# Preparation phase of a decoder layer: value arrays stored in longer rows, and four mask buffers instead of two

### What is the reference?

```python
q, k, v = heads(x @ Wq + bq), heads(x @ Wk + bk), heads(x @ Wv + bv)
attn = softmax(q @ k.T / sqrt(hd) + alibi_bidirectional_bias)       # self attention
x = layernorm(x + (attn @ v) @ Wf + bf)
scores = where(mask == 0, -1e9, heads(x) @ heads(ctx).T / sqrt(hd)) # cross attention, no projections
x = layernorm(x + softmax(scores) @ heads(ctx))
up, gate = act_qdq(x @ lpbq(w_up).T), act_qdq(x @ lpbq(w_gate).T)   # feed-forward
x = layernorm(x + act_qdq(act_qdq(gate * sig(gate)) * up) @ lpbq(w_down).T)
```

### Which lines change?

Value arrays: `v65` and `u65` hold both groups of a batch (eight tiles of 128 tokens instead of four), and are stored once for every two groups, with rows of 8 x 65 x 2 = 1040 bytes instead of 4 x 65 x 2 = 520 bytes. The bytes stored are the same. Mask tiles: each of the three tiles of a mask piece (the int32 input, the bfloat16 form, the float16 form) has four buffers instead of two, so that a buffer is written again one group later, and the input is loaded four tiles ahead instead of two. The room for the new buffers, and for the weight tiles `gh` and `gl`, is that of the float32 projection weights `w32`, which are no longer used once they are split; three waits on `wsplit` guard this. The last group loads four mask tiles that nothing uses, where it loaded two.

```diff
-        v65 = sb("v65", [P, H, TG, VW], F16)
+        v65 = sb("v65", [P, H, 2 * TG, VW], F16)
...
-        u65 = sb("u65", [P, H, TG, VW], F16)
-
-        m32 = [sb(f"m32_{j}", [P, S], I32) for j in range(2)]
-        mb = [sb(f"mb_tile{j}", [P, S], BF16) for j in range(2)]
-        nq = [sb(f"nq_tile{j}", [P, S], F16) for j in range(2)]
+        u65 = sb("u65", [P, H, 2 * TG, VW], F16)
+
+        flat = lambda t, dt: t[:].rearrange("p k n -> p (k n)").bitcast(dt)
+        m32 = [sb(f"m32_{j}", [P, S], I32)[:] for j in range(2)] + [flat(w32[1], I32)[:, j * S:(j + 1) * S] for j in range(2)]
+        mb = [sb(f"mb_tile{j}", [P, S], BF16)[:] for j in range(2)] + [flat(w32[2], BF16)[:, j * S:(j + 1) * S] for j in range(2)]
+        nq = [sb(f"nq_tile{j}", [P, S], F16)[:] for j in range(2)] + [flat(w32[2], F16)[:, j * S:(j + 1) * S] for j in range(2, 4)]
...
-        gh = [sb(f"g_hi{j}", [P, KT, P], F16) for j in range(NW)]
-        gl = [sb(f"g_lo{j}", [P, KT, P], F16) for j in range(NW)]
+        halves = w32[0][:].bitcast(F16).rearrange("p k (r q) -> p (k r) q", q=P)
+        gh = [halves[:, j * KT:(j + 1) * KT, :] for j in range(NW)]
+        gl = [halves[:, (NW + j) * KT:(NW + j + 1) * KT, :] for j in range(NW)]
...
# SyncE
-                def rows(dram, i, v):
-
-                    return dram[ds(i * H, H), :, v * TG:(v + 1) * TG, :].rearrange("h p t w -> p h (t w)")
+                def rows(dram, i):
+
+                    return dram[ds(i * H, H)].rearrange("h p t w -> p h (t w)")
...
+                sp.wait_ge(wsplit, 2)
+                for j in range(2, TG):
+                    load_mask(j, j)
...
-                            if kind == "o" and n == NO - 1:
+                            if kind == "o" and n == NO - 1 and v == 1:
                                 sp.wait_ge(l_done, g * NO + NO + 4)
-                                sp.dma_start(rows(v_dram, i, v), v65[:].rearrange("p h t w -> p h (t w)")).then_inc(v_out, 16)
+                                sp.dma_start(rows(v_dram, i), v65[:].rearrange("p h t w -> p h (t w)")).then_inc(v_out, 16)
                             if kind == "u" and n == TG - 1:
                                 sp.wait_ge(ul_done, g * TG + TG)
-                                sp.dma_start(rows(v2_dram, i, v), u65[:].rearrange("p h t w -> p h (t w)")).then_inc(u_out, 16)
+                                if v == 1:
+                                    sp.dma_start(rows(v2_dram, i), u65[:].rearrange("p h t w -> p h (t w)")).then_inc(u_out, 16)
...
                             if kind == "m":
-                                t, j = g * TG + n, n % 2
+                                t = g * TG + n
                                 sp.wait_ge(m_made, t * 2 + 2)
-                                load_mask(t + 2, j)
-                                sp.dma_start(mb_dram[ds(t * P, P), :], mb[j][:]).then_inc(mb_out[j], 16)
+                                load_mask(t + TG, n)
+                                sp.dma_start(mb_dram[ds(t * P, P), :], mb[n]).then_inc(mb_out[n], 16)
...
# VectorE
                 def mask_inputs(g, v, n):
-                    j = n % 2
-                    dve.wait_ge(m_in[j], g * 32 + (n // 2 * 16 + 16))
-                    dve.wait_ge(mb_out[j], g * 32 + n // 2 * 16)
-                    dve.wait_ge(m_turned, g * TG + max(n - 1, 0))
-                    nc.vector.tensor_scalar(mb[j][:], m32[j][:], 0.0, -BIG * BIG, ALU.is_equal, ALU.mult).then_inc(m_made, 1)
-                    nc.vector.tensor_scalar(nq[j][:], m32[j][:], 0.0, -BIG, ALU.is_equal, ALU.mult).then_inc(m_made, 1)
+                    if n == 0:
+                        dve.wait_ge(wsplit, 3)
+                    dve.wait_ge(m_in[n], g * 16 + 16)
+                    dve.wait_ge(mb_out[n], g * 16)
+                    dve.wait_ge(m_turned, g * TG)
+                    nc.vector.tensor_scalar(mb[n], m32[n], 0.0, -BIG * BIG, ALU.is_equal, ALU.mult).then_inc(m_made, 1)
+                    nc.vector.tensor_scalar(nq[n], m32[n], 0.0, -BIG, ALU.is_equal, ALU.mult).then_inc(m_made, 1)
```

More of the change, by code:

```diff
@@ L201, in preparation_phase @@
         c_out, u_out = sem("c_out"), sem("u_out")
-        m_in, mb_out, nk_out = [sem(f"m_in{j}") for j in range(2)], [sem(f"mb_out{j}") for j in range(2)], sem("nk_out")
+        m_in, mb_out, nk_out = [sem(f"m_in{j}") for j in range(TG)], [sem(f"mb_out{j}") for j in range(TG)], sem("nk_out")
         m_made, m_turned, m_copied = sem("m_made"), sem("m_turned"), sem("m_copied")
@@ L227, in load_mask @@
                 def load_mask(t, j):
-                    sp.dma_start(m32[j][:], mask[ds(t % (B * ST) * P, P), :]).then_inc(m_in[j], 16)
+                    sp.dma_start(m32[j], mask[ds(t % (B * ST) * P, P), :]).then_inc(m_in[j], 16)
                 def load_weight(i, k):
@@ L296, in _ @@
                                     sp.dma_start(w_dram[j][ds(i * 3 + (k // 3 * FT + k % 3), 1)].rearrange("o p n -> (o p) n"),
-                                                 src[k % NW][:].rearrange("p k q -> p (k q)")).then_inc(g_out[k % NW], 16)
+                                                 src[k % NW].rearrange("p k q -> p (k q)")).then_inc(g_out[k % NW], 16)
                 sp.wait_ge(q_out, 32 * NG)
@@ L300, in _ @@
                 sp.wait_ge(c_out, 32 * NG)
-                for s in (v_out, u_out, nk_out):
-                    sp.wait_ge(s, 16 * NG)
+                sp.wait_ge(nk_out, 16 * NG)
+                for s in (v_out, u_out):
+                    sp.wait_ge(s, 16 * (NG // 2))
+                for n in range(TG):
+                    sp.wait_ge(mb_out[n], 16 * NG)
+                    sp.wait_ge(m_in[n], 16 * (NG + 1))
                 for v in range(2):
-                    sp.wait_ge(mb_out[v], 16 * 2 * NG)
-                    sp.wait_ge(m_in[v], 16 * (2 * NG + 1))
                     sp.wait_ge(x_in[v], 16 * (NG // 2 + 1))
@@ L346, in _ @@
                                 for k in range(ST):
-                                    mm = nc.tensor.transpose(mask_t[:, k, :], nq[n % 2][:, k * P:(k + 1) * P], c["idh"][:])
+                                    mm = nc.tensor.transpose(mask_t[:, k, :], nq[n][:, k * P:(k + 1) * P], c["idh"][:])
                                 mm.then_inc(m_turned, 1)
@@ L370, in _ @@
                 act.wait_ge(b_in, 16 * 10)
+                act.wait_ge(wsplit, 1)
                 with act.Fori(0, NG // 2) as i:
@@ L384, in _ @@
                                 act.wait_ge(c_in[v], i * 16 + 16)
-                                if n == 0:
-                                    act.wait_ge(u_out, g * 16)
-                                nc.scalar.copy(u65[:, :, n, 0:HD], by_head(cs[v][:, n])).then_inc(uh_done, 1)
+                                if n == 0 and v == 0:
+                                    act.wait_ge(u_out, i * 16)
+                                nc.scalar.copy(u65[:, :, v * TG + n, 0:HD], by_head(cs[v][:, n])).then_inc(uh_done, 1)
                             if kind == "c":
@@ L402, in _ @@
                                 act.wait_ge(g_out[k % NW], i * 96 + k // 3 * 32)
-                                nc.scalar.mul(gh[k % NW][:], w_t[:], FSCALE).then_inc(g_hi, 1)
+                                nc.scalar.mul(gh[k % NW], w_t[:], FSCALE).then_inc(g_hi, 1)
             @block.vector
@@ L416, in split_projection @@
                     nc.vector.tensor_scalar(src[:], src[:], WSCALE, None, ALU.mult).then_inc(one, 1)
-                    dve.wait_ge(one, 2 * TG + j * 5 + 1)
+                    dve.wait_ge(one, 4 * TG + j * 5 + 1)
                     order = lambda t, k: t[:, k, :].rearrange("p (n r e) -> p r n e", r=2, e=HD)
@@ L422, in split_projection @@
                     for k in range(KT):
-                        dve.wait_ge(one, 2 * TG + j * 5 + 2 + k)
+                        dve.wait_ge(one, 4 * TG + j * 5 + 2 + k)
                         mm = nc.vector.tensor_tensor(order(wl[j], k), given(k), order(wh[j], k), ALU.subtract)
@@ L444, in mask_inputs @@
                 def mask_inputs(g, v, n):
-                    j = n % 2
-                    dve.wait_ge(m_in[j], g * 32 + (n // 2 * 16 + 16))
-                    dve.wait_ge(mb_out[j], g * 32 + n // 2 * 16)
-                    dve.wait_ge(m_turned, g * TG + max(n - 1, 0))
-                    nc.vector.tensor_scalar(mb[j][:], m32[j][:], 0.0, -BIG * BIG, ALU.is_equal, ALU.mult).then_inc(m_made, 1)
-                    nc.vector.tensor_scalar(nq[j][:], m32[j][:], 0.0, -BIG, ALU.is_equal, ALU.mult).then_inc(m_made, 1)
+                    if n == 0:
[5 more added lines that the diff above has]
+                    nc.vector.tensor_scalar(nq[n], m32[n], 0.0, -BIG, ALU.is_equal, ALU.mult).then_inc(m_made, 1)
                 for t in (v65, u65):
-                    for tt in range(TG):
+                    for tt in range(2 * TG):
                         nc.vector.memset(t[:, :, tt, HD:HD + 1], 1.0).then_inc(one, 1)
@@ L484, in _ @@
```

(15 more changed lines are left out.)

### What does the profiler show before the change?

One profiled execution on the slowest core, in us unless ns is written; L12 is line 12 of the kernel. 1 busy time (PEld: TensorE's weight loads), 2 busy tenths in 40 slices (PEclk: granted clock), 3 DMA queues, 4 the chain that ended last, 5 costly groups with the idle time before them and its releaser, 6 DMA issues. The chain is left out here.

```text
span 3298.2 us, 79323 instructions
## 1 busy us (share of the span) xinstructions
PE 2655.0 (80%) x24114; PEld 1432.6 (43%) x24114; DVE 2426.0 (74%) x4633; ACT 1751.6 (53%) x3234; POOL 2008.6 (61%) x1479
## 2 busy tenths in 40 slices
PE   6888748888886969999999999904998899301999
PEld 3444325555553525555555555502444333100444
DVE  7778757777774777888888888765433899785776
ACT  2433327777775526666666666601332666585333
POOL 2334369999997309999999999943000566441000
PEclk9999969999998979999999999956999999755999
DMA  7999934444445651131131221176333677587332
GB/s 242 298 304 289 308 101 130 136 131 129 131 140 179 231 189 36 46 96 51 43 98 45 66 81 48 48 270 207 137 119 146 205 249 244 184 307 303 122 121 83
DMA packets 339452, 518.73 MB, mean 157 GB/s; under 512 B 36165, under 2 KB 169029, under 8 KB 339354
## 3 DMA queue, kind: packets, MB, share of 16 engines
q1 hardware_dynamic: 331066, 499.72, 47.4%
q0 software_dynamic: 2752, 9.44, 0.9%
q10 hardware_dynamic: 5536, 8.40, 0.7%
HBM read 278.56 MB, written 202.67 MB: 146 GB/s over the span
## 5 line engine op out<-in xcount | busy, mean ns | idle before, releaser
L1085 POOL TENSOR_TENSOR cross_plo<-cross_p 128x1024 f16<-128x1024 f32 x448 | 906.4, 2056 | 73.8 <-ACT cross_p L923 69.7
L923 ACT ACTIVATE cross_p<-cross_st 128x512 f32<-128x512 f32 x1024 | 556.1, 595 | 289.3 <-PE cross_st L857 289.3
L998 DVE CUSTOM_DVE_ANT_0 cross_junk<-cross_sc,cross_mb 128x1024 bf16<-128x1024 f32 x512 | 619.3, 1220 | 110.1 <-PE cross_sc L818 98.3
L1085 POOL TENSOR_TENSOR self_plo<-self_p 128x1024 f16<-128x1024 f32 (+7 forms) x512 | 576.7, 1161 | 20.4 <-ACT self_p L923 20.1
L923 ACT ACTIVATE self_p<-self_st,self_strip 128x512 f32<-128x512 f32 (+3 forms) x768 | 415.3, 582 | 149.1 <-PE self_st L855 118.2
L998 DVE CUSTOM_DVE_ANT_0 self_junk<-self_sc,self_strip 128x1024 bf16<-128x1024 f32 (+7 forms) x512 | 371.3, 753 | 141.9 <-PE self_sc L818 136.0
L852 PE MATMUL cross_st<-cross_qa,cross_ka 97*128 97x512 f16 x1024 | 390.6, 381 | 2.3 <-ACT cross_p L923 1.9
L857 PE MATMUL cross_st<-cross_nm,idbig 128*128 128x512 f16 x1024 | 390.0, 381 | 0.0
L818 PE MATMUL cross_sc<-cross_ka,cross_qa 96*128 96x512 f16 x1024 | 311.3, 386 | 21.9 <-DMA cross_ka<-scr_k_hi 16.6
L1927 PE MATMUL d_acc<-wd_hi,d_oh 128*128 128x512 f16 x384 | 146.7, 382 | 204.4 <-DVE d_ol L1965 204.4
L880 PEld LDWEIGHTS cross_o<-cross_vh,cross_p 128*128 128x128 bf16 x4096 | 270.1, 97 | 75.1 <-issue 21.8
(11 more groups left out here) (241 smaller groups left out, 6007.2 us busy)
## 6 DMA issues: line engine op xcount, KB each, us to landing
self_strip<-self_strips SPq DMA_DIRECT2D x68, 516.0 KB, 3.2
v_g<-scr_gate SPq DMA_DIRECT2D x97, 256.0 KB, 3.8
scr_gate<-gt_y SPq DMA_DIRECT2D x96, 256.0 KB, 2.0
scr_h<-v_h SPq DMA_DIRECT2D x96, 256.0 KB, 2.4
j_h<-scr_h SPq DMA_DIRECT2D x48, 512.0 KB, 6.0
m<-in_mask_Bx1xSxS_ik SPq DMA_DIRECT2D x34, 512.0 KB, 7.6
d_o<-scr_o SPq DMA_DIRECT2D x9, 1536.0 KB
scr_up<-v_y SPq DMA_DIRECT2D x48, 256.0 KB, 3.5
```

Of the source, the lines that this page charges most:

```text
L923: nc.scalar.activation(p32[u % NPR][:, q0:q1], stp[cc % 2][:, 0:q1 - q0], ACT.Exp, bias=bias, scale=SM).then_inc(expd, 1)
L998: nc.vector.tensor_tensor_reduce(junk[slot % 2][:, 0:w], sc[slot % 2][:, 0:w], bias, 1.0, -3e38, ALU.add, ALU.max, qmax[n % 2][:, qt:qt + ...
L1085: nc.gpsimd.tensor_tensor(plo[u % NPR][:, q], p32[u % NPR][:, q], high[:, q], ALU.subtract).then_inc(lo_g, 1)
```

### What were the times without the change?

| what | value |
|---|---|
| time, median of 3 runs | 3291.91 us (3290.72 to 3293.62) |
| time of the profiled execution | 3299.95 us |
| its span | 3298.2 us |
| busy, PE / DVE / ACT / POOL | 80% / 74% / 53% / 61% of the span |
| moved by DMA over the span | 518.73 MB, mean 157 GB/s |
| preparation: last of TensorE's work in it | a little after 400 us from the start |
| 80 to 400 us, DMA share by stretches of 40 us | 1.01 to 1.09 |
| 80 to 400 us, TensorE busy by stretches of 40 us | 33.21 to 37.05 us |

### Did it help?

Change in run time: -1.1%.

The changed kernel took 3257.51 us (median of 4 runs, 3255.55 to 3260.62) against 3292.76 us of the kernel before in the runs beside it: 35.3 us less, a ratio of 0.9888 with a 95% interval of 0.9873 to 0.9904. The profiled execution took 3258.97 us, with a span of 3257.1 us.

The account below looks back on a forecast made before the run. The change was taken to act only in preparation, with most work on TensorE and DMA share near 1. A 30 us gain from TensorE's 50.5 us of waits, against 1 to 2 us of cost, led to 3263 us (3244 to 3283).

Parts of the forecast that it names:

- TensorE's waits as the bound of the gain, of which 60% would go: Preparation: TensorE's 50.5 us of waits behind late mask and weight tiles cap the gain; 60% counted, 30 us.
- VectorE waits for the store of a mask tile: Preparation: VectorE stands 55.4 us before mask pieces until the store two places earlier lands; four buffers give over 40 us.
- The shorter queue as the second side of the gain: Preparation's DMA queue: eight fewer value-store bursts of some 8 us save about 60 us of DMA time, not all on path.
- The way to a slower kernel: Preparation's value stores: rows costing by bytes make bursts of some 16 us, delaying queued transfers; 3312 us, chance of slower 0.05.
- 1 to 2 us of cost for the extra loads and waits: Preparation: the extra mask loads and the waits on the split weights cost 1 to 2 us.

### Why was the prediction right?

Forecast were 3263 us (3244 to 3283) and a gain of about 30 us; measured were 3257.5 us and 35.3 us.

**The main cause** is the rotation of the mask tiles. With two buffers, the load of an input tile and the store of a finished one had to land within two mask pieces, behind all other transfers of the phase; VectorE, which works in order, waited 55.4 us for that, and TensorE behind it. With the four buffers alone and the value stores as they were, two sets of runs gave 0.9903 and 0.9893 of the time before, that is 32 to 35 us (0.97% and 1.07% of 3292.8), out of 0.9888 for the whole change. That the wait was the cause shows in the counter-test: with four buffers for the stored tile alone, VectorE waited 43.5 us for the input tile instead, TensorE still stood 13.1 us behind mask tiles and 30.6 behind weight tiles, and the ratio was 0.9986.

- *TensorE's waits as the bound of the gain, of which 60% would go.* Right, a little low. Waits behind late mask and weight tiles fell from 50.5 us to 13.8 (1.3 and 12.5), that is 37 us or 73%. The share itself was a guess that no row gave, so that it came this near is partly luck.
- *VectorE waits for the store of a mask tile.* Incomplete. The profile puts a wait down to whatever came last; the input load was nearly as late. The step did no harm because the change gives both a longer rotation, but from it alone one would have enlarged one tile and gained 4.6 us (0.14% of 3295.7).
- *The shorter queue as the second side of the gain.* This was mis-sized. Forecast were 60 us of DMA time, from 8 us a store. At the end of the phase, where only a value store is left in the queue, 520-byte rows move 191 GB/s and 1040-byte rows 330 GB/s: 5.6 us for 1.065 MB, 6.5 us for 2.13 MB, and so 16 x 5.6 - 8 x 6.5 = 38 us, an estimate: the last 520-byte store took about 5 to 6 us from its first row to its last in the four traces of kernels that store once per group, which gives about 30 to 45 us. It was also mostly off the path: with the long rows alone the ratio was 0.9969, about 10 us, and VectorE still waited 49.3 us, while TensorE's waits behind weight tiles fell from 24.6 to 14.3 us; on top of the four buffers they made 3.9 us, with overlapping ranges.
- *The way to a slower kernel: if rows cost by their bytes, a batch's store is a long burst, and the time 3312 us.* (Its own terms, four late bursts of 3 us for each of two arrays, make 24 us and so 3316.) The condition did not hold, since rows of twice the length moved at about 1.7 times the rate. But the danger was real: the same batch stores cut into 520-byte rows gave 1.0001 of the time before, with ScalarE waiting 17.1 us for the single value buffer and attention starting 35 instead of 23 us after TensorE's last matmul.
- *Not in the forecast: the clock.* After the longest of TensorE's idle gaps (3.4 to 4.2 us) the matmuls took 0.63 instead of 0.38 us. Over 100 to 340 us the mean granted clock was 0.96 of 2.4 GHz before and 0.99 after. With 1.2 GHz as the other level, that is about 19 and 5 us at half speed, worth about 7 us of work (an estimate from rounded means). A gap is not always followed by it: after gaps of 2.4 to 2.5 us the matmuls went to 0.63 us in one trace of the changed kernel and stayed at 0.38 in its other.
- *1 to 2 us of cost for the extra loads and waits.* At the start nothing is to be seen: the first matmul of the v projection's third term comes at 58.3 us instead of 58.4. At the end, 4 us go back: the last matmul starts 46.3 us earlier, attention 42.2 us, with the DMA queue empty at about 378 instead of 420 us: 21 us behind TensorE's last matmul, where it had been 17.

The sum closes: up to its last matmul TensorE stood idle for 73.4 us before and 36.6 after, and was busy for 329.4 and 319.9 us with the same number of instructions. That is 37 and 9 us, against 46 us at the last matmul, 42 at the start of attention and 41.1 in the span. Of the 9 us, the clock explains about 7 by the estimate above. That the medians differ by only 35.3 us is due to the profiled execution of before, which lay 7.2 us above its median of 3292.8 us, where that of after lay 1.5 us above its own.

What stays open is whether the long rows bring a gain of their own once the buffers are there; 3.9 us with overlapping ranges does not decide it.

### What carries over to other kernels?

When an in-order engine waits for a buffer, list every transfer that must land before the buffer's next turn and give all of them room together: the wait that the profile names is only the last of them, and widening that one alone moved 55.4 us of waiting to 43.5 us under another name. A transfer that joins several stages into one needs the longer contiguous rows it was meant for, or a second buffer; with the rows left short it cost as much as the rest of the change had won. And saved DMA time counts only where a wait for a transfer ends on the critical path: some 38 us (an estimate) saved alone were worth about 10.

### What did the runs show of the hardware?

The same value arrays, stored alone at the end of the phase: totals of the kernel before (520-byte rows) for 1 us (415 to 416) and for the 2 us behind it (416 to 418), then of the kernel after (1040-byte rows) for 2 us (375 to 377).

```profile
DMA packets 590, 0.31 MB, mean 307 GB/s; under 512 B 0, under 2 KB 590, under 8 KB 590
```
```profile
DMA packets 734, 0.38 MB, mean 191 GB/s; under 512 B 0, under 2 KB 734, under 8 KB 734
```
```profile
DMA packets 638, 0.66 MB, mean 330 GB/s; under 512 B 4, under 2 KB 638, under 8 KB 638
```

In the two windows of 2 us the 16 engines move 734 short or 638 long rows, which is 44 and 50 ns of engine time for a row: a row of twice the length cost 15% more. This is no fixed price: in the microsecond before, within the same store, a short row took 27 ns, and why the rate then fell is not shown. The long rows kept to 322 to 343 GB/s from 373 to 377 us in both traces of the changed kernel. The Trainium skill (DMA: Bandwidth & Descriptors, Specifications) gives 512 bytes as the least transfer for line rate; here 520-byte rows ran at 307 and then 191 GB/s, against 383 to 396 GB/s in full slices of longer ones, so the measurement decides.

Also unexpected was how long SyncE takes to issue behind a value store. The store itself takes 0.38 us to issue in the kernels before and after; the load that follows it takes 1.2 to 5.9 us before and 4.2 to 5.4 us after. With two short-row stores in a row SyncE was 5.04 us in issuing them, too, and then 5.15 us in issuing the load behind them; everything later in its order waits for that. What holds it is not shown.
